# Cross-attention block: the first chunk's x plus bias goes into the buffer of x2, and the order around the third chunk's rows is changed

**Profile.** One profiled execution on the slowest core, in us unless ns is written; L12 is line 12 of the kernel. 1 busy time (PEld: TensorE's weight loads), 2 busy tenths in 40 slices (PEclk: granted clock), 3 DMA queues, 4 the chain that ended last, 5 costly groups with the idle time before them and its releaser, 6 DMA issues.

```text
span 357.7 us, 6107 instructions
## 1 busy us (share of the span) xinstructions
PE 347.9 (97%) x2248; PEld 269.1 (75%) x2248; DVE 240.8 (67%) x422; ACT 177.5 (50%) x232; POOL 77.1 (22%) x63
## 2 busy tenths in 40 slices
PE   7989999999999999999999999999999999999997
PEld 7764355678668885788668895788668885789896
DVE  4996666887556893788666893788666881674451
ACT  6568475544565536644565536544545536431320
POOL 7479304110150005400150005400150020002000
PEclk9999999999999999999999999999999999999999
DMA  7861302370225410471225410470225500430101
GB/s 248 325 246 66 114 20 91 52 205 6 73 94 159 101 61 34 112 172 55 74 90 149 109 61 31 110 195 30 67 99 132 129 4 31 113 46 2 59 2 59
DMA packets 24837, 34.23 MB, mean 96 GB/s; under 512 B 5187, under 2 KB 13943, under 8 KB 24559
## 3 DMA queue, kind: packets, MB, share of 16 engines
q1 hardware_dynamic: 23776, 32.56, 31.0%
q10 hardware_dynamic: 1039, 1.37, 1.2%
HBM read 7.93 MB, written 4.19 MB: 34 GB/s over the span
## 4 chain that ended last, share of the span: by engine, by line
PE 85%; DVE 7%; DMA 3%; ACT 2%; issue 1%; POOL 1%; SPq 1%; DVEq 0%; POOLq 0%; ACTq 0%
PE ps L1261 25%; PE ps L1108 21%; PE ps L1122 8%; PE ps L1135 7%; PE ps L1075 5%; PE ps L991 5%; PE ps L984 5%; PE ps L957 5%; DVE neg_max L709 2%; PE ps L1278 2%; DMA o_raw<-in_ctx 1%; DMA h_full<-max_inv 1%; PE ps L1026 1%; DVE xt_lo L696 1%; DVE qt_lo L701 1%
## 5 line engine op out<-in xcount | busy, mean ns | idle before, releaser
L556 ACT ACTIVATE probs<-ps 77x1024 f32<-77x1024 f32 x64 | 62.1, 1017 | 56.1 <-PE ps L1075 54.4
L1261 PE MATMUL ps<-w_hi,h_hi 128*128 128x256 f32 x240 | 71.2, 296 | 0.3 <-issue 0.2
L613 ACT ACTIVATE h_full<-ps,par 128x512 f32<-128x512 f32 x64 | 43.7, 688 | 54.4 <-PE ps L1108 54.3
L1261 PE MATMUL ps<-w_hi,h_lo 128*128 128x256 f32 x240 | 67.5, 281 | 0.0
L1261 PE MATMUL ps<-w_lo,h_hi 128*128 128x256 f32 x240 | 67.4, 281 | 0.0
L1261 PEld LDWEIGHTS ps<-w_hi,h_hi 128*128 128x128 f32 x240 | 45.2, 188 | 18.7 <-issue 16.3
L709 DVE TENSOR_REDUCE neg_max<-ps 128x8 fp32r<-128x616 f32 x56 | 42.5, 793 | 9.4 <-PE ps L991 9.4
L1261 PEld LDWEIGHTS ps<-w_lo,h_hi 128*128 128x128 f32 x240 | 45.2, 188 | 0.0
L1261 PEld LDWEIGHTS ps<-w_hi,h_lo 128*128 128x128 f32 x240 | 45.2, 188 | 0.0
L1108 PE MATMUL ps<-x2t_hi,w_hi 128*128 128x512 f32 x128 | 41.0, 401 | 0.4 <-DVE x2t_lo L808 0.4
L1108 PE MATMUL ps<-x2t_hi,w_lo 128*128 128x512 f32 x128 | 40.1, 394 | 0.0
(11 more groups left out here) (114 smaller groups left out, 534.0 us busy)
## 6 DMA issues: line engine op xcount, KB each, us to landing
q_stack<-qt_hi SPq DMA_DIRECT2D x32, 256.0 KB, 2.4
x<-in_x SPq DMA_DIRECT2D x8, 512.0 KB, 3.3
q_stack<-qt_lo SPq DMA_DIRECT2D x16, 256.0 KB, 4.9
out<-x SPq DMA_DIRECT2D x7, 512.0 KB, 2.8
h_full<-o_raw SPq DMA_DIRECT2D x14, 128.0 KB, 2.6
h_full<-max_inv SPq DMA_DIRECT2D x7, 256.0 KB, 4.4
h_lo<-o_raw SPq DMA_DIRECT2D x12, 128.0 KB, 2.6
h_lo<-max_inv SPq DMA_DIRECT2D x6, 256.0 KB, 5.0
```

The source lines that it names most:

```text
L556: act.activation(probs[0:NK, g % PTR, :, :], PAIR[g % 2][0:NK], ACT.Exp, scale=SCALE).then_inc(S["exp_ready"], 1)
L613: act.activation(h_full[:, f, :], BANK[CD[f % 2]], ACT.Silu, bias=par[:, B1 + f:B1 + f + 1]).then_inc(S["h_full_ready"], 1)
L1261: last = pe.matmul(BANK[CD[s]][:, q * D:(q + 1) * D], h[a][:, f, (2 * s + q) * P:(2 * s + q + 1) * P], w2[w][:, f, :], start=(f == 0 and q ...
```

**Starting point.**

- median of 3 runs: 367.99 us (359.21 to 369.65)
- the profiled execution: 359.56 us, span 357.7 us
- granted TensorE clock in it, share of full: 1.000
- PE, matmul: 347.9 us busy, 97% of the span
- DVE: 240.8 us, 67%
- ACT: 177.5 us, 50%
- POOL: 77.1 us, 22%
- chain that ended last: PE 85%, DVE 7%, DMA 3%, ACT 2%
- a third-chunk row fetch (x<-in_x): 512 KB, 3.3 us to landing

**Task.**

```python
def ref(q_x, kv_x, Wq, Wkv, Wo, bo, ln_q_g, ln_q_b, ln_kv_g, ln_kv_b, W1, b1, W2, b2):
    q = layernorm(q_x, ln_q_g, ln_q_b) @ Wq.T
    kv = layernorm(kv_x, ln_kv_g, ln_kv_b) @ Wkv.T
    # 16 heads, softmax over the 77 keys
    attn = softmax(einsum('bhqd,bhkd->bhqk', q, k) * scale)
    out = einsum('bhqk,bhkd->bhqd', attn, v)
    x = q_x + out @ Wo.T + bo
    h = silu(x @ W1.T + b1)
    return x + h @ W2.T + b2
```

**Change tried.**

- `add_bo(FIRST)` writes x + bo into `x2[0]` and leaves `xs[0]` as it is. `add_o(FIRST)` reads it from there. GpSimd waits ahead of it until the weights that lay in `x2[0]` have been copied and read.
- SyncE fetches the third chunk's rows after the second chunk's maxima have been sent, and waits only for `xbo_ready`.
- VectorE does the third chunk's statistics ahead of `add_o(FIRST)` and normalises ahead of `x2_lo(FIRST)`; the copies `save_o(SECOND, 2)`, `split_h(FIRST, 0)` and `split_h(FIRST, 1)` come later. GpSimd does `norm(THIRD)` ahead of `choose_keys(1)`.
- ScalarE does `turned_x2(FIRST)` ahead of the load of silu's table.
- TensorE turns x2 ahead of `values(SECOND, 2)`, turns the third chunk's rows after the first up tile, does the scores of the third chunk in fours as the loop does, and leaves out six transposes of the identity (`keep_busy`).

```diff
+        def with_bo(c):
+            return x2[0] if known(c, FIRST) else xs[c[1]]
...
# SyncE
+            sp.wait_ge(S["xbo_ready"], 1)
+            sp.dma_start(xs[0][:], x_d[2]).then_inc(x_loaded[0], 16)
             sp.wait_ge(S["w2_lo_ready"], 1)
             gather_o(SECOND, 0)
             gather_o(SECOND, 1)
-            sp.wait_ge(S["x2_ready"], upto(FIRST, 2, 2))
-            sp.dma_start(xs[0][:], x_d[2]).then_inc(x_loaded[0], 16)
...
# GpSimd
-                pool.tensor_tensor(xs[u][:], xs[u][:], bo_row[:].unsqueeze(1).broadcast_to([P, QT, D]),
+                pool.tensor_tensor(with_bo(c)[:], xs[u][:], bo_row[:].unsqueeze(1).broadcast_to([P, QT, D]),
...
+            pool.wait_ge(S["late_ready"], 1)
+            pool.wait_ge(S["vd_ps"], 2)
             add_bo(FIRST)
...
             spread_keys(1)
+            norm(THIRD)
             pool.wait_ge(S["st_ps"], upto(SECOND, NP, NP))
             choose_keys(1)
             part2(SECOND, THIRD, FIRST, True)
-            norm(THIRD)
-            pool.wait_ge(S["h_lo_ready"], 2)
+            pool.wait_ge(S["h_lo_ready"], 1)
             add_bo(THIRD)
...
# ScalarE
+            turned_x2(FIRST, CD_BANKS)
             fetch_silu()
-            turned_x2(FIRST, CD_BANKS)
...
             silu_of(FIRST, 0)
+            turned_hi(THIRD, TURNED)
+            silu_of(FIRST, 1)
             projected_v(2)
-            silu_of(FIRST, 1)
             projected_v(3)
             silu_of(FIRST, 2)
-            turned_hi(THIRD, TURNED)
-            silu_of(FIRST, 3)
             queries_hi(THIRD, PROJ)
...
-            silu_of(FIRST, 4, 5)
+            silu_of(FIRST, 3, 4, 5)
...
# VectorE, add_o
-                                      xs[u][:, q, :], ALU.add).then_inc(S["x2_ready"], 1)
+                                      with_bo(c)[:, q, :], ALU.add).then_inc(S["x2_ready"], 1)
...
             save_o(SECOND, 1)
-            add_o(FIRST, CD_BANKS)
-            save_o(SECOND, 2)
-            x2_lo(FIRST, CD_BANKS)
             stats_of(THIRD)
             mean_var(THIRD)
+            add_o(FIRST, CD_BANKS)
+            dve.wait_ge(S["at_ps"], KT)
+            normalise(THIRD)
+            x2_lo(FIRST, CD_BANKS)
+            save_o(SECOND, 2)
             save_o(SECOND, 3)
             invert_sums(SECOND, 0)
-            dve.wait_ge(S["at_ps"], KT)
-            normalise(THIRD)
-            split_h(FIRST, 0)
             for k in range(KT):
                 turned_lo(THIRD, TURNED, k)
+            split_h(FIRST, 0)
             invert_sums(SECOND, 1)
-            split_h(FIRST, 1)
...
             o_lo(SECOND, 1)
+            split_h(FIRST, 1)
...
# TensorE
             pair_scores(SECOND, 7)
+            turn_x2(FIRST, CD_BANKS)
             values(SECOND, 2)
-            turn_x2(FIRST, CD_BANKS)
             values(SECOND, 3)
             pe.wait_ge(S["exp_ready"], upto(SECOND, NP, NP))
+            up_tile(FIRST, 0)
+            turn_x(THIRD, TURNED, 0)
+            turn_x(THIRD, TURNED, 1)
+            up_tile(FIRST, 1)
             project_v(2, PROJ[0])
-            up_tile(FIRST, 0)
-            up_tile(FIRST, 1)
             project_v(3, PROJ[1])
             up_tile(FIRST, 2)
-            turn_x(THIRD, TURNED, 0)
-            turn_x(THIRD, TURNED, 1)
-            up_tile(FIRST, 3)
             pe.wait_ge(S["v_ready"], B)
             project_q(THIRD, PROJ)
-            scores(THIRD, 0, True, (0,))
+            up_tile(FIRST, 3)
+            scores(THIRD, 0, True)
             up_tile(FIRST, 4)
-            scores(THIRD, 0, True, (1,))
-            scores(THIRD, 1, True, (0,))
+            scores(THIRD, 1, True)
...
             up_tile(FIRST, 7)
-            scores(THIRD, 3, True, (1,))
-            keep_busy(BANK["A"], 6)
             turn_max(THIRD, TURNED[0])
```

More of the change, by code:

```diff
@@ L1218, in _ @@
             pair_scores(SECOND, 7)
+            turn_x2(FIRST, CD_BANKS)
             values(SECOND, 2)
-            turn_x2(FIRST, CD_BANKS)
             values(SECOND, 3)
             pe.wait_ge(S["exp_ready"], upto(SECOND, NP, NP))
+            up_tile(FIRST, 0)
+            turn_x(THIRD, TURNED, 0)
+            turn_x(THIRD, TURNED, 1)
+            up_tile(FIRST, 1)
             project_v(2, PROJ[0])
-            up_tile(FIRST, 0)
-            up_tile(FIRST, 1)
             project_v(3, PROJ[1])
             up_tile(FIRST, 2)
-            turn_x(THIRD, TURNED, 0)
-            turn_x(THIRD, TURNED, 1)
-            up_tile(FIRST, 3)
             pe.wait_ge(S["v_ready"], B)
             project_q(THIRD, PROJ)
-            scores(THIRD, 0, True, (0,))
+            up_tile(FIRST, 3)
+            scores(THIRD, 0, True)
             up_tile(FIRST, 4)
-            scores(THIRD, 0, True, (1,))
-            scores(THIRD, 1, True, (0,))
+            scores(THIRD, 1, True)
             up_tile(FIRST, 5)
-            scores(THIRD, 1, True, (1,))
-            scores(THIRD, 2, True, (0,))
+            scores(THIRD, 2, True)
             up_tile(FIRST, 6)
-            scores(THIRD, 2, True, (1,))
-            scores(THIRD, 3, True, (0,))
+            scores(THIRD, 3, True)
             up_tile(FIRST, 7)
-            scores(THIRD, 3, True, (1,))
-            keep_busy(BANK["A"], 6)
             turn_max(THIRD, TURNED[0])
```

**Predicted.** TensorE was taken as the bound, busy almost without a gap from 45 us; 1.87 us removed against about 0.4 us of new waiting gave about 1.5 us net, 359.56 to 358.0 us, range 356.0 to 367.0 us.

**Outcome.** The kernel now needs 1.8% more time.

| | before | changed |
|---|---|---|
| median | 364.48 us (359.21 to 369.65, 4 executions) | 366.44 us (366.18 to 366.76, 4 executions) |
| profiled execution | 359.56 us, span 357.7 us | 366.18 us, span 364.4 us |
| mean granted TensorE clock in the profile | 1.000 | 0.966 |

The ratio is 1.0177, with a 95% interval of 1.0132 to 1.0222. It sets the four executions of the changed kernel against only those of the kernel before that lie near 360 us (359.21 and 360.97), and the other two, 367.99 and 369.65 us, stand outside it; this matters for all that follows.

A forecast was written before the change was run, and what follows sets the result against it.

The forecast's parts named there:

- one clock for every execution: Whole kernel: the forecast started from the one profiled execution, 359.56 us, and took about 1.5 us off it.
- the spread of the earlier runs: Whole kernel: 359.21 to 369.65 us, said to be far more than the change moves, so the range reaches up.
- The strongest slower case that was named: Third chunk's rows late, or statistics delaying `add_o`, the x2 turn, up tiles and queries: some 3 us, ending at 361.5 us.
- they fit into VectorE's idle time: Statistics ahead of `add_o`, 1.39 us plus a little aggregation, against 1.25 us idle before that add and about as long earlier.
- The sum for the reordered stretch: TensorE's reordered stretch: 1.87 us taken away, about 0.4 us of new idle time, net about 1.5 us or 0.4%.
- The four items that were to go: TensorE: x2's low part 0.40 us, third chunk's low part 0.41, six transposes 0.82, turned maxima 0.24; together 1.87 us.
- The new wait ahead of the turning of x2: TensorE after the last score pair at 55.66 us: x2's second half is added until 56.01 us, about 0.4 us idle.

**Why the prediction was wrong on the outcome, and how near its sum came.**

**The main cause of the measured outcome is TensorE's clock, not the reordering.** All four executions of the changed kernel that were measured first took 366.18 to 366.76 us, and in each the mean granted clock was 0.966 or 0.967. Their profile shows half the clock, 1.2 GHz, from 33 to 56 us, ahead of anything that TensorE does in another order, and 9.0 us lost between the first attention-value matmuls at 32.38 us and the output projection at 60.06 us. The ratio of 1.0177 compares them with executions of the kernel before that by their times, 359.21 and 360.97 us, kept 2.4 GHz. Run again, the changed kernel took 357.42 to 357.98 us in the four of eight executions that kept the clock and 366.51 to 367.33 us in the four that lost it; the kernel before, beside it, took 358.93 to 361.17 us with the clock and 367.93 to 369.33 us without (and once 363.97 us at 0.986). Like against like the change is faster: at the full clock 0.9942 (0.9912 to 0.9971).

**The step that failed: one clock for every execution.** The prediction took its 358.0 us from a profile with the full clock throughout and read the spread of the earlier runs, 359.21 to 369.65 us, as scatter that only widens the range. It was two levels, 8 to 9 us apart, and which one an execution meets weighs about five times what the change weighs. The spread itself was the sign: the profiled execution of 359.56 us stood at its low end, so the profile could not show what the 368 us were made of. The strongest slower case that was named, late rows or late statistics that hold up the x2 add and all behind it, put at 361.5 us though its 3 us on top of 358.0 us make 361.0, did not happen: the second half of the x2 add waited 0.69 us for TensorE's projection, so the statistics ahead of it were over in time. The prediction had said that they fit into VectorE's idle time, and they do so only in part: with the aggregation they take 1.78 us, VectorE had idled 1.06 us ahead of the first half of the add, and at the full clock that half now starts at 53.85 instead of 53.38 us. The turning of x2 waits for the second half, so this cost nothing.

**Whether the change makes the fall more frequent stays open.** It came in 8 of 12 executions of the changed kernel, in 18 of 56 of the kernel before whose clock is on record (four of these at a mean of 0.985 or 0.986), and in 4 of 10 with the new buffer and the early fetch alone. Where both kernels were run beside each other again it was 4 of 8 against 7 of 20. TensorE's instructions up to the fall are the same in both. The first four in a row may be no more than luck; these numbers don't decide it.

**What lets the clock fall is shown in part.** Idle time is not enough to explain it: with 14 transposes of the identity in the three gaps at 18, 23 and 27 us the fall still came in 1 of 5 executions of the changed kernel and 2 of 11 of the kernel before, once with TensorE busy for 8.70 of the 9 us ahead of it. What stands just ahead of it and through most of it, between full-size matmuls (128*128), are narrow matmuls, whose tiles have 16 or 64 rows or 32 columns. With ten full-size transposes set among them the clock stayed up in all 12 executions, at a median of 359.22 us. So what TensorE does there very likely has a part in it: at the 7 falls in 20 of the kernel before beside them, twelve executions in a row without one would come by chance less than once in a hundred times. That it is the narrowness is not shown: the transposes also filled a last wait of 0.22 us, and narrow matmuls in their place were not tried. Nor does it alone decide, as the same program lost the clock in some executions and kept it in others. The Trainium skill, in "TensorE: Matmul & The Clock Gate", section "What's actually happening", says that the window over which the monitor behind the clock gate looks is free-running and doesn't start anew with a kernel. The runs fit this, though none shows it: the changed kernel lost the clock in 4 of 8 executions and kept it in the others.

**The sum for the reordered stretch came near, in part by luck.** Predicted was 1.5 us less: 1.87 us of TensorE's waits and transposes taken away and one new wait. Measured at the full clock, between the two output projections that enclose the stretch, were 1.79 us (31.04 instead of 32.83 us), with the 273.3 us behind them unchanged. A new wait of 0.92 us and a gain of 1.07 us were both missed and nearly cancel. By its terms:

- The four items that were to go did go: 0.40 us of waiting ahead of the first up tile (the matmuls from x2 to the hidden layer), 0.41 us ahead of the query projection, the six transposes, 0.82 us, and 0.24 us ahead of the turned maxima. A wait of 0.17 us ahead of the first scores of the third chunk went with them, which makes 2.04 us. In the kernel before:

```profile
71.28 0.56 PE L991 MATMUL ps<-k_diag,qt_hi 128*128 128x308 f32 x2 [0.17 <-DVE qt_lo L701]
```

- The new wait ahead of the turning of x2 was put at about 0.4 us and measured 0.40 us.
- A second new wait was missed. The last scores of the third chunk now wait 0.76 and 0.16 us for maxima. VectorE does those maxima behind a low part that it has to wait for, as its timeline in the changed kernel at the full clock shows:

```profile
72.51 1.51 DVE L715 TENSOR_REDUCE neg_max<-ps 128x8 fp32r<-128x616 f32 x2
75.41 0.69 DVE L808 TENSOR_TENSOR xt_lo<-o_raw,xt_hi 128x512 fp32r<-128x512 f32 x1 [1.40 <-ACT xt_hi L626]
76.02 2.94 DVE L715 TENSOR_REDUCE neg_max<-ps 128x8 fp32r<-128x616 f32 x4
```

  VectorE idles 1.40 us for ScalarE's copy, which stands behind a silu (74.17 us) in ScalarE's list, and the maxima that TensorE needs come after it, at 76.02 us.
- A gain was missed as well. The terms so far make 2.04 - 0.40 - 0.92 = 0.72 us, and 1.07 us are left. Of these 0.24 us are two gaps inside groups of scores of the kernel before, at 75.6 and 77.9 us, too short to stand in the rows. The other 0.83 us are busy time: TensorE is busy for 31.36 us of the stretch before and 29.71 us after, 1.65 us less, of which the transposes are 0.82 us. Groups of the stretch in the kernel before (busy time, mean ns of one), then in the changed one at the full clock:

```profile
L991 PE MATMUL ps<-k_diag,qt_hi 128*128 128x308 f32 x16 | 3.8, 328 | 0.4 <-DVE qt_lo L701 0.2
L1122 PE MATMUL ps<-probs,v_ones 77*32 77x512 f32 x16 | 2.1, 605 | 0.0
L1060 PE MATMUL ps<-x 128*77 128x256 f32 x8 | 2.1, 386 | 0.0
```

```profile
L997 PE MATMUL ps<-k_diag,qt_hi 128*128 128x308 f32 x16 | 3.4, 323 | 0.9 <-DVE neg_max L715 0.9
L1128 PE MATMUL ps<-probs,v_ones 77*32 77x512 f32 x16 | 1.9, 598 | 0.0
L1066 PE MATMUL ps<-x 128*77 128x256 f32 x8 | 1.9, 379 | 0.0
```

  The same 16, 16 and 8 matmuls are busy for 0.4, 0.2 and 0.2 us less. The single matmul is hardly shorter (323 instead of 328 ns), so it is the groups that take less: a four of scores takes 0.73 us in the changed kernel, a two 0.55 us. Both groups of values now stand together, and so do both projections of v, and three of the four fours of scores run without a gap inside. That this is the cause wasn't tried by itself.

**What to carry to other kernels.**

Where the times of a kernel lie on two levels, look at the granted clock of each execution before its times are compared or a profile is taken for the kernel, and compare executions at the same clock only. A busy TensorE was not enough here to keep 2.4 GHz: the kernel before lost it in about a third of its executions, in a stretch with many narrow matmuls, and once, with its gaps filled, with TensorE busy for 8.70 of the 9 us ahead. With ten full-size transposes set into that stretch the changed kernel kept the clock in all 12 executions. Its median was 1.5 us above that of the changed kernel at the full clock, with 0.6 us of it shown in that stretch, where the fall cost 9 us. Where TensorE is busy nearly all the time, an earlier start of a chunk is worth the gaps that it closes, here 2.0 us together with the six transposes left out. Each reordering should be checked for the new waits that it opens, here 1.3 us, and for what TensorE's groups of matmuls take in the new order, here 0.8 us less.

**What the runs showed of the hardware.**

- The granted clock fell to 0.50 while TensorE was busy for 7.24 of the 8 us ahead in the changed kernel, and for 8.70 of 9 us in the kernel before with filling. It stayed there through 23 us in which TensorE was busy for 22.68 us, and rose between 56 and 58 us, where 128-row transposes had begun to stand among the narrow matmuls.
- The fall cost 9.0 us and did not double the stretch: 18.69 us became 27.68 us, about 24 us of them at half the clock. The groups of 512-column value matmuls went from 1.06 to 1.93 us, the score pairs only from 0.46 to 0.71 us.
- A smaller loss exists too: four of the 56 executions of the kernel before had a mean clock of 0.985 or 0.986 and took 363.97 to 364.88 us. No profile shows one of them.
